# A fused two-layer transformer on one core: new tables for the order in which five engines take their steps

### What is the reference?

```python
x = x + _L0_xattn_ref(_layernorm(x), ctx, ...)  # 16 heads of 8, RMS norm on q and k, softmax, projection
x = x + _L0_ffn_ref(_layernorm(x), ...)         # 128 -> 512 -> 128, rounded weights and activations, conv of 3 taps, silu
x = x + _L1_xattn_ref(_layernorm(x), ctx, ...)  # one head, softmax, output joined with the input, linear 256 -> 128
x = x + _L1_ffn_ref(_layernorm(x), ...)         # 8 experts of width 256, gate softmax, silu(g) * u, down
...
K = max(1, int(S / E * CAPACITY))               # set with S = 512, E = 8, so K = 128: all tokens of a sequence
```

### What does the change do?

All tables of `TURNS` but the first (`n`) and the last (`c`) kind of each engine get another order of their letters. Each new string has as many of each letter as the old one, so every engine issues the same instructions on the same tiles with the same waits, in another interleaving of the stages; nothing else in the kernel changes. Buffers, banks and semaphores are the same. The core of the diff (the other kinds and ACT and SP change in the same manner):

```diff
 TURNS = {
     "pe": {
         "n": "nnnnnnn",
-        "wna": "wnnnaaaaaawaaaaaaaaaanaanwaawaaaawaaaaaanaaaaaaaaaaana",
...
-        "nabdc": ("cbcbacancacacacdacacbdcaacabadnacbbadbccabcancabcnbcaacbcdacaccaacbdabbccabcabccdaccaabcaabccacbaad"
-                  "abcncbcbaadccabcacncaadccnacbcdabcca"),
...
+        "wna": "wnnawwanaaaaanaaaaaaaaaaaaaaaaaaaanwaaaaaaaaaaaanaanaw",
...
+        "nabdc": ("ccbbacaaccadcacacancbdcacaabadancbbadaccacbcncbcbaadccccacbaabcbabdccbacbcadccaabcaaccaaacbbcbac"
+                  "abnbdaancaccacnbacacadcdcacbcadnbcca"),
...
     "dve": {
         "n": "nnnnnnnnnnnnnnnnn",
-        "wna": "wnnnwnnaaaaaaannaaanaaawannannaaanaanaanaanaaaaaaaaaaawaaaanwaaaaaaa",
...
-        "nabdc": ("bbcccadacabdbcaacbbbaccnnacdbcaadababaccbacdcdnbbbdcndacabaacaccnacanbcnacbanbncaccbcaanbccnnacn"
-                  "cnabaabacbandcbcabbbcaanadccbdbbbddnccabcbcacbbacaaaaaccdacbcddbdddacca"),
...
+        "wna": "wnwnnwaannaaanaaaannaaaannnnnaaaaaaannaaaaanaaaaaaaaanaaawaaaaaaaawa",
...
+        "nabdc": ("cbbccadacabcdbacdabcabbcaaanncdbnbccabaaacdbdccbbcadancbcdabccabcacnnaanancbcnacbnccbacnbcanccba"
+                  "abcnbbcaaaannacabbcabncbdadbcadbcabaabdncadaccbcbbccacaaadcdbaddbdcdcca"),
...
     "pool": {
...
-        "nabdc": ("babacccdcbcbccanbaabnabacdnaccbabbcbadaaccccccccaaccdbacccabbcbaabadaccacabbbcacncadcaaancaacbdb"
-                  "dacaccandccaaacbaccandcaccbcaadbccaa"),
...
+        "nabdc": ("cabbbccbdbcbbcccacbaanccabccccaccccaaacaacdabdbanbaaacbacdcnadnabadcbcbcccdacbcaaaaabbbccadacnc"
+                  "cncnbddcccaaccbbbaaaaacacaccaadcaaca"),
```

More of the change, by code:

```diff
@@ L67 @@
         "n": "nnnnnnn",
-        "wna": "wnnnaaaaaawaaaaaaaaaanaanwaawaaaawaaaaaanaaaaaaaaaaana",
-        "nab": "aabaaaababnaaabaanbbabbnnbbaaabababaaabaaanbbabaanbbaaaabaabbaaabaaaaanba",
-        "nabd": "babaaabaaabdbaaaadbndabndbabaanbbbaadabbaaabadnbdbanaabaabanaaaabdadaabbaaabadadaban",
-        "nabdc": ("cbcbacancacacacdacacbdcaacabadnacbbadbccabcancnbcaacbcdacaccaacbdabbccabcabccdaccaabcaabccacbaad"
-                  "abcncbcbaadccabcacncaadccnacbcdabcca"),
[L73 to L76, removed]
+        "wna": "wnnawwanaaaaanaaaaaaaaaaaaaaaaaaaanwaaaaaaaaaaaanaanaw",
+        "nab": "baaanbaaaabababaaanbababnabbanabbabbaaabaaabaaabbaaaanabbabnbbaaanaaaabaa",
+        "nabd": "babdaanbaabaabaaabbdadnabdbbaanbabbabnbaadaadaabbndaaaaanbaaaababadababaaaadbdabdnaa",
+        "nabdc": ("ccbbacaaccadcacacancbdcacaabadancbbadaccacbcncbcbaadccccacbaabcbabdccbacbcadccaabcaaccaaacbbcbac"
+                  "abnbdaancaccacnbacacadcdcacbcadnbcca"),
+        "abdc": ("cadacccacacbabcaaccacbacdcbabdacdaccbabdcaccacaabbcbacbaaacdaccbabbdacccaccbacbaaaccaabbcdacbcac"
+                 "bbdaacacccabcbacadccaccabdcac"),
+        "bdc": "cbccbccccccbddcbccdbcbdbccccbcdcbbccdccbbbcdccccbbbcccbbccbccbdccdbccbccccbccdccdcb",
+        "dc": "cccccccccdcccccdccdccdcccccccccddccccdccccdccccdccccccdccdc",
         "c": "cccccccccccccccccccccccccccccccccccccccccccccccc",
@@ L80 @@
         "n": "nnnnnnn",
[L81 to L89, removed]
+        "wna": "awannwawnaaaaaaaaaaaanaaaaanaaaawaaaawaaaaaaaaaanaaaan",
+        "nab": "anaabbaaabaabaaanbbbabnaaababbabaaaaanbabaabbaababbaababaaanabbnabaaaanaa",
+        "nabd": "badnbbaaaabaaaaabdbdanbabbbaadbndabaaababndaabanadaabaababaaadaabbabaabbaaabandddnaa",
+        "nabdc": ("bcccacbcaaanacacdcdbcacabaadbcaanbcbcdcbaaccanccnbcdaaccccababbccadabcbacccadcacbaabcdcaaaabnbac"
+                  "caccbaaabcacbacbacbaccddnaccccbdcnaa"),
+        "abdc": ("dccccaaacbcaaaaccbcabdaabcdcbaccacbcdaaccadccaabbacacabacdbbaacabcbdcccbdcacaaccabbcacbaabbcadac"
+                 "acaaccbcabbaccbacccdaccacdacb"),
+        "bdc": "cbccbccccdccbcdbcdcbcbcbcdcccbcbdbcdbcbcbcbdccbcbcccbcccbccbccdbccbccbccbccdcbdccdc",
+        "dc": "ccdccccccccdccccdccccccdcccccdcdcdccccccccccdcdcccccccdcccd",
         "c": "cccccccccccccccccccccccccccccccccccccccccccccccc",
@@ L93 @@
         "n": "nnnnnnnnnnnnnnnnn",
-        "wna": "wnnnwnnaaaaaaannaaanaaawannannaaanaanaanaanaaaaaaaaaaawaaaanwaaaaaaa",
[L95 to L98, removed]
-        "nabdc": ("bbcccadacabdbcaacbbbaccnnacdbcaadababaccbacdcdnbbbdcndacabaacaccnacanbcnacbanbncaccbcaanbccnnacn"
-                  "cnabaabacbandcbcabbbcaanadccbdbbbddnccabcbcacbbacaaaaaccdacbcddbdddacca"),
[L101 to L105, removed]
+        "wna": "wnwnnwaannaaanaaaannaaaannnnnaaaaaaannaaaaanaaaaaaaaanaaawaaaaaaaawa",
+        "nab": ("abbaanabbaabbbnabaaabbnaabbbbnanabbnaabaaanabaababaanbbnbnnabnaaabanababbnanbbbbaabbbnaaaabaaaaa"
+                "baan"),
+        "nabd": ("bbdanbbbbabnaaaabbdbaabaabbddabaddbnabanbbndnanaadananabanbnnnbabnanaabaanaaaabbbabababbdbadddab"
+                 "baabaabdaadbaaddbdnadad"),
+        "nabdc": ("cbbccadacabcdbacdabcabbcaaanncdbnbccabaaacdbdccbbcadancbcdabccabcacnnaanancbcnacbnccbacnbcanccba"
+                  "abcnbbcaaaannacabbcabncbdadbcadbcabaabdncadaccbcbbccacaaadcdbaddbdcdcca"),
+        "abdc": ("bcabccadcabcaccbbcdbbacbadabccadbcaaccbadadcbacbcccbaaaadcadaabacabccbaacbbacccabaccbcabacbacabb"
+                 "daadbcbbdcaadacacbabcbdbcccbbbcaaacbccaaadcacddcbddadc"),
+        "bdc": ("bcbcdccdcbbcccdbbbcdbbccbbccddbccbdccdcbcbbcbcbbbcccdbbccbccbbbcccbcbccdcbdbcbbddbcbbccccccccddd"
+                "cdcbcbdd"),
+        "dc": "cccccccddcdccccccdcccccddcdcdccccccddccccccccdccdcdccccccccdddcddcd",
         "c": "cccccccccccccccccccccccccccccccccccccccccccccccc",
@@ L109 @@
         "n": "nnnnnnn",
-        "wna": "wwwnnnaaaaaaaaaaaaawaanaaawanaaanaanaaaaaaaaaaaaaaaaaa",
-        "nab": "aaaaababababbbbbanbaaaaabanbaaaaababanbabaaaaanabbaaabaaanbbaaabababbanna",
-        "nabd": "badbabbbaaanaabbbdnanbaaabadbdabadanaaaadaaabnaanabbnaaadaaaadbaabadbadababdabaababb",
-        "nabdc": ("babacccdcbcbccanbaabnabacdnaccbabbcbadaaccccccccaaccdbacccabbcbaabadaccacabbbcacncadcaaancaacbdb"
-                  "dacaccandccaaacbaccandcaccbcaadbccaa"),
[L115 to L118, removed]
+        "wna": "wwnanaaawaaaaaaanaaanaaaaaaaanaaawawaaaaaaaaanaaaaaaan",
+        "nab": "aaaaaabaaabaanaabaaaanbbabbabbaabaabnbaaaabnnnaaabaabanabaabababbbaaabbba",
+        "nabd": "baadaabnbbnbnaaabbaabaaddaaadabbaaaabdandbbaadaaaaanabadaaaaaaabnbbbanaadbbbbabdabda",
+        "nabdc": ("cabbbccbdbcbbcccacbaanccabccccaccccaaacaacdabdbanbaaacbacdcnadnabadcbcbcccdcacbcaaaaabbbccadacnc"
+                  "cncnbddcccaaccbbbaaaaacacaccaadcaaca"),
+        "abdc": ("acbaccbcaadabccaaabaaababdcaaabcaaabbcaacaccbabcccccccbcaacdacdcacbccccbbabadaddabaaabaacdccccab"
+                 "acbbacaccdabcdbcccacccbccaccd"),
+        "bdc": "bcbcbcbdccbccbcdbbbcdcccccdbccccccccbbccbbccbdcccbdccdcbcccccddbbccccbdccbccdccbcbb",
+        "dc": "cccccccdcccccdccccdccccdccccdccdcdcccdcccccccdccccccccccdcd",
         "c": "cccccccccccccccccccccccccccccccccccccccccccccccc",
@@ L122 @@
         "n": "nnnnnnn",
[L123 to L131, removed]
+        "wna": "awannwawaaaaaanaaaaaanaaaaaanwaaaaanaaaaaaaaaaaaaaanwa",
+        "nab": "aaabaabnabaabbbbaaanbabaaaaabaaaaaababnbbbaaanbbaaabaaabaabbnbbaanabanaaa",
+        "nabd": "badddbabbaabbaaaaaabaaaaadadaabnbdnanbabnbdbabbbaadabbnbaadaaanbaabdaaabaaaabnaaaabd",
+        "nabdc": ("cbdccdaccacbccccaacadbabacbccbbacccbacaaabbadccccadbcdcaaacccaabcbcbccnncacccbaccccabaanaaadncbc"
+                  "aanaaaadaaabbbanbcbdbdabcdccnacaaacc"),
+        "abdc": ("accaaacbbbccccbcbcccbabaaccccddcccbcaacccbabaaaaacbcaaacbaaaaaabccccbdcacaaaabccadcccadbdacdbacd"
+                 "abcabcddcaabccaabcbccacabcadb"),
+        "bdc": "ccbbccdbcccbccdccdcbbcdcbccbccccccbbccbcccdbbcdccbccbcccbccdccbcbcdcbdbccdbcdbccbbc",
+        "dc": "cccccdccccccdcccccccdccccccdcdccdcccccdcdcdcdcccccccccccdcc",
         "c": "cccccccccccccccccccccccccccccccccccccccccccccccc",
```

### What does the profiler show before the change?

The page is one execution under the profiler, slowest core; times in us unless marked ns, Lnnn a source line. Parts: engine busy times, 40 slices in busy tenths (PEclk is TensorE's granted clock), DMA queues, the critical chain, the costliest instruction groups (busy, mean ns, idle before and its releaser), DMA issues.

```text
span 1232.3 us, 27099 instructions
## 1 busy us (share of the span) xinstructions
PE 1095.8 (89%) x9701; PEld 773.0 (63%) x9701; DVE 995.6 (81%) x2728; ACT 827.9 (67%) x1685; POOL 675.9 (55%) x827
## 2 busy tenths in 40 slices
PE   2466577999989899999999999999999999989998
PEld 1233344675757576675767676776767676767776
DVE  3568686988989898989989898989889798867653
ACT  1244455786858686776868686777868686858655
POOL 3202122656573746657573847556574738465775
PEclk9657677999999999999999999999999999999999
DMA  6120212121211212131211213021312203011000
GB/s 205 30 54 20 45 28 61 28 61 39 55 35 30 60 33 48 37 62 38 56 35 34 56 34 64 19 62 38 60 39 44 39 22 60 6 39 26 19 10 9
DMA packets 151395, 53.62 MB, mean 44 GB/s; under 512 B 116832, under 2 KB 150624, under 8 KB 150880
## 3 DMA queue, kind: packets, MB, share of 16 engines
q1 hardware_dynamic: 149248, 47.82, 17.9%
q10 hardware_dynamic: 2016, 4.08, 0.9%
HBM read 24.73 MB, written 4.19 MB: 23 GB/s over the span
## 4 chain that ended last, share of the span: by engine, by line
PE 67%; DVE 9%; SPq 7%; POOL 6%; ACT 5%; issue 3%; DMA 2%; POOLq 0%; DVEq 0%; ACTq 0%
PE py L743 14%; SPq L437 6%; PE pa L594 5%; PE pa L561 4%; PE pg L733 3%; PE pu L733 3%; PE pu L735 3%; PE pg L734 3%; PE pu L734 3%; PE pg L735 3%; PE pa L584 3%; POOL xn L910 3%; PE pb L641 2%; PE pa L601 2%; PE pa L743 2%
## 5 line engine op out<-in xcount | busy, mean ns | idle before, releaser
L951 POOL TENSOR_TENSOR moe<-moe 128x512 f32<-128x512 f32 x256 | 328.1, 1285 | 295.8 <-DVE moe L1296 156.2
L743 PE MATMUL py<-wd_s,moe 128*128 128x128 f32 x1856 | 245.6, 276 | 2.5 <-POOL moe L951 2.0
L743 PEld LDWEIGHTS py<-wd_s,moe 128*128 128x128 f32 x1856 | 232.2, 192 | 19.3 <-issue 2.8
L872 ACT ACTIVATE tg<-pg 128x512 f32<-128x512 f32 x232 | 139.2, 600 | 94.5 <-PE pg L735 94.3
L1144 DVE TENSOR_REDUCE q_st<-pa 128x4 f16<-128x480 f32 x256 | 168.3, 657 | 27.9 <-PE pa L561 27.3
L1296 DVE SCALAR_TENSOR_TENSOR moe<-tg,pg 128x512 f32<-128x512 f32 x232 | 157.5, 679 | 27.3 <-ACT tg L872 26.5
L806 ACT ACTIVATE probs<-pa 120x512 f32<-120x512 f32 x256 | 139.4, 602 | 28.6 <-PE pa L584 28.0
L886 ACT ACTIVATE moe<-pu 128x512 f32<-128x512 f32 x232 | 140.2, 604 | 25.7 <-PE pu L735 23.9
L561 PE MATMUL pa<-kbd,qht 128*128 128x480 f16 x256 | 99.9, 390 | 32.2 <-DVE q_st L1144 24.3
L733 PE MATMUL pg<-x4h,wg_h 128*128 128x512 f16 x232 | 89.2, 385 | 19.6 <-DVE moe L1296 17.9
L910 POOL TENSOR_SCALAR xn<-x,lnm,lnr 128x128 f32<-128x128 f32 x192 | 88.6, 475 | 5.2
(11 more groups left out here) (196 smaller groups left out, 2530.8 us busy)
## 6 DMA issues: line engine op xcount, KB each, us to landing
kbd<-kht SPq DMA_DIRECT2D x512, 3.8 KB
xin<-in_x SPq DMA_DIRECT2D x16, 256.0 KB, 2.8
xres<-in_x SPq DMA_DIRECT2D x16, 256.0 KB, 3.0
out_x<-acc SPq DMA_DIRECT2D x16, 256.0 KB, 3.3
ctxt_a<-in_ctx_t SPq DMA_DIRECT2D x16, 240.0 KB, 2.7
ctxt_b<-in_ctx_t SPq DMA_DIRECT2D x16, 240.0 KB, 3.0
ctxn_b<-in_ctx SPq DMA_DIRECT2D x16, 240.0 KB, 3.8
wd_s<-in_wd ACTq DMA_DIRECT2D x1, 1024.0 KB, 9.8
```

The lines of the kernel that those rows point to most:

```text
L743: mm = pe.matmul(moe_y(g, e)[:, j, :], hu[:, u % 3, j * S:(j + 1) * S], wd_s[:, u, :], start=(half == 0 and j == 0), stop=(half == 1), ski ...
L872: act.activation(tg[:, u % 2, :], moe_bank("g", g, u)[:, :], ACT.Tanh, scale=0.5 / WSCALE).then_inc(tg_done.sem, 1)
L951: pool.tensor_tensor(hu[:, u % 3, :], gw[:, u % 3, :], us[:, u % 3, :], ALU.mult)\
```

### How fast was the old version?

| | before |
|---|---|
| median of 3 | 1236.25 us (1234.33 to 1236.91) |
| the profiled execution | 1234.33 us, its span 1232.3 us |
| mean granted clock of TensorE | 0.950 |
| TensorE matmul busy | 1095.8 us (89%) |
| VectorE busy | 995.6 us (81%) |
| ScalarE busy | 827.9 us (67%) |
| GpSimd busy | 675.9 us (55%) |
| chain that ended last | PE 67%, DVE 9%, SPq 7%, POOL 6%, ACT 5%, issue 3% |

### What did the forecast say?

TensorE was taken to bound the 12 full periods, busy 65.53 of 68.00 us in one. From 1236 us, -2 us for the full periods, with the early mixed stretches called even, gave 1234 us; range 1218 to 1252 us.

### Did it help?

Slower: a run takes 0.63% more time than it did.

| | before | changed |
|---|---|---|
| median of 8 | 1234.76 us | 1242.87 us |
| the profiled execution, its span | 1234.33 us, 1232.3 us | 1241.23 us, 1239.2 us |
| ratio of the times | | 1.0063, 95% interval 1.0046 to 1.0080 |

The account below looks back on a forecast made before the run.

Parts of the forecast that it names:

- -0.2 us each: In the 12 full periods: each moves by -0.2 us, -2 us together, with 0.5 us either way open.
- The way to the other side: In the full period: one displaced step makes TensorE wait for VectorE, 0.8 us in each of 12, ending at 1246 us.
- open terms of 6 and 8 us: Uncertainty either way: 6 us for the full periods (0.5 us each), 8 us for the first two mixed stretches.
- I call that even: First two mixed stretches: delay of group 1 and earlier attention of group 0 called even, 8 us open either way.
- The credit that was set against it: First two mixed stretches: attention of group 0 starts earlier, set against the delay of group 1; no separate size given.
- little to give: In the tail: TensorE is busy 65.40 of 70 us, so there is little to give.

### Why was the prediction wrong?

The forecast was 1234 us, a little faster; the changed kernel took 1242.87 us against 1234.76, 0.63% more. The time lay inside the range of 1218 to 1252 us, on the other side than forecast. The measured cause has three parts, and the largest is that in TensorE's order for the full periods two score maxima (L561, each reduced by VectorE at L1144) now follow each other with no expert matmuls between; they are called the pair here. With that one exchange undone in the changed kernel the ratio to the kernel before fell from 1.0063 (1.0046 to 1.0080) to 1.0020 (1.0004 to 1.0037), about 5 of the 8 us, give or take 3. Other measures of the same pair are smaller: the new full tables alone, which contain it, cost 0.28% (0.06% to 0.49%) or 3.5 us, and in eight traces the twelve full periods together took 2.8 us more on average in the four kernels with the pair (824.67 us) than in the four without it (821.84 us). All of them fit some 3 us.

**The full periods: "-0.2 us each".** This step, the term that made the forecast a gain, failed. As a reading of the undisturbed period it was near: 68.11 us before, 68.03 us after, in which TensorE stays the bound. But not all of the twelve periods are undisturbed, and the extra loss sits in those that are not. These are TensorE rows of the changed kernel in a clean full period:

```profile
498.46 0.36 PE L561 MATMUL pa<-kbd,qht 128*128 128x480 f16 x1 [0.97 <-DVE q_st L1144]
498.46 0.10 PEld L733 LDWEIGHTS pu<-x4h,wu_h 128*128 128x128 f16 x1
498.66 0.38 PE L733 MATMUL pu<-x4h,wu_h 128*128 128x512 f16 x1
498.88 0.38 PE L734 MATMUL pu<-x4l,wu_h 128*128 128x512 f16 x1
```

and the same place in the period from 353.61 to 424.31 us:

```profile
357.56 0.56 PE L561 MATMUL pa<-kbd,qht 128*128 128x480 f16 x1 [0.97 <-DVE q_st L1144]
357.56 0.10 PEld L733 LDWEIGHTS pu<-x4h,wu_h 128*128 128x128 f16 x1
357.91 0.63 PE L733 MATMUL pu<-x4h,wu_h 128*128 128x512 f16 x1
358.34 0.63 PE L734 MATMUL pu<-x4l,wu_h 128*128 128x512 f16 x1
```

Both maxima write one PSUM bank, so the second waits 0.97 us for VectorE to reduce the first. In the kernel before, the up matmuls of expert slice 1 filled that time and left 0.33 us:

```profile
559.86 0.36 PE L561 MATMUL pa<-kbd,qht 128*128 128x480 f16 x1 [0.33 <-DVE q_st L1144]
```

In a clean period the added idle costs nothing: with the exchange undone a clean period is again 68.03 us. The cost comes when the clock falls with it: the starts of the matmuls are then 0.43 us apart (358.34 - 357.91) and not 0.22. The granted clock dropped from its upper level, 2.4 GHz, to the lower one, 1.2 GHz, at 357.2 us, near the end of the 0.97 us wait, and was up again by 361 us; TensorE had also been idle for 1.31 us shortly before, with four matmuls between the two idle pieces. The Trainium skill (TensorE: Matmul & The Clock Gate, Part 1: The HAM clock gate) names the same two effective clocks, 2.4 and 1.2 GHz, and says that activity is what releases the upper one; the doubled spacing behind the idle time agrees. All four executions with the pair show falls in their full periods, six in all, each beginning within the last 0.33 us of such a wait; the four without the pair show none in 48 periods. It is a matter of chance too: the other 42 of the 48 periods with the pair waited 0.97 us there as well (one of them 1.45 us) and kept their clock. Without the six (70.77 us each on average) the periods of both orders are alike, 68.43 us on average with the pair and 68.49 us without, so in these traces the loss of the full periods is that of the falls.

The half clock costs more than its own matmuls. Here is VectorE's quantisation (L1184, L1188) and GpSimd's normalisation (L910) in the clean period:

```profile
501.93 0.91 DVE L1184 TENSOR_SCALAR xn<-xn,sc 128x128 f32<-128x128 f32 x4
502.87 1.09 DVE L1188 TENSOR_SCALAR xn<-xn,am 128x128 f32<-128x128 f32 x4
...
502.11 2.10 POOL L910 TENSOR_SCALAR xn<-x,lnm,lnr 128x128 f32<-128x128 f32 x4
```

and in the disturbed one:

```profile
362.34 2.13 DVE L1184 TENSOR_SCALAR xn<-xn,sc 128x128 f32<-128x128 f32 x4
364.51 1.78 DVE L1188 TENSOR_SCALAR xn<-xn,am 128x128 f32<-128x128 f32 x4
...
361.35 1.81 POOL L910 TENSOR_SCALAR xn<-x,lnm,lnr 128x128 f32<-128x128 f32 x4
366.35 0.66 PE L625 MATMUL pb<-id_f,xn 128*128 128x128 f32 x4 [1.19 <-DVE xn L1188]
```

VectorE begins to reduce the last of the four score maxima 7.36 us into the period and not 6.04 us, its quantisation starts 0.99 us after GpSimd's normalisation instead of 0.18 us before it, and then takes 3.91 us for 2.00. TensorE waits 1.19 us more at L625, and the period ends 2.67 us late (70.70 for 68.03). That the two engines slow each other when they meet is read from these two sets of rows; no run took one of them away. The Trainium skill (SBUF — State Buffer, SBUF: two separate sides) says that the two engines share one pair of ports, which whoever starts first holds for its whole instruction, on VectorE's side for an operation in a two-port mode or with two SBUF inputs. No row shows in which mode VectorE's operation ran; that the slowed engine changes with the order of the starts, VectorE 3.91 us in one case and GpSimd 2.10 us for 1.81 us in the other, agrees.

The fall is one way into this meeting and not the only one. In all 96 full periods of the eight traces the length goes with the moment at which the quantisation starts, counted from the start of that normalisation:

| start of the quantisation | periods | length, us |
|---|---|---|
| 0.44 to 0.16 us before | 56 | 67.95 to 68.33 |
| 0.05 us before to 0.06 us behind | 10 | 68.81 to 69.30 |
| 0.09 to 0.33 us behind | 14 | 68.11 to 68.86 |
| 0.40 to 1.28 us behind | 16 | 70.15 to 71.01 |

Six of the last 16 had the fall. In the other ten TensorE waited 0.60 to 1.55 us ahead of the last maximum for the transfer that writes `kbd`, with either order of the two maxima (six without the pair, one of them in the kernel before, and four with it). With the pair undone one such period took 70.57 us at a start 1.01 us behind and full clock, beside 70.70 us at 0.99 us behind with the fall. By these two periods nearly all of what a fall costs is this meeting.

**The way to the other side.** The prediction named one displaced step that makes TensorE wait for VectorE, at 0.8 us in each of 12 periods, 1246 us. The displaced step was there, and its added wait, 0.97 - 0.33 = 0.64 us, was near that; the time it gave, 1246 us, was nearer to the measured one than the forecast was, partly by luck, as the early and late tables had their share. Its price was not one per period: nothing in a clean period, about 2.7 us in one or two periods of twelve. That wait could have been found beforehand, since the table of the change shows maximum 2 directly behind maximum 1 and the bank they share is in the code. The prediction compared GpSimd's order in the two tables, found it the same, and did not read TensorE's so closely. Its open terms of 6 and 8 us add up to 1220 to 1248 us; the stated range was somewhat wider.

**The ramp: "I call that even".** Also wrong in size. VectorE rounds the weights between the statistics and the moments of group 1's norm, as the prediction read from the table:

```profile
37.45 0.86 DVE L1032 BATCH_NORM_STATS2 stats<-xin 128x6 f32<-128x128 f32 x4
...
41.30 0.43 DVE L1073 TENSOR_SCALAR w_i<-hr 128x512 f16<-128x512 f32 x1
41.76 0.38 DVE L1038 BATCH_NORM_AGGREGATE mv<-stats 128x2 f32<-128x6 f32 x4
```

The moments start at 41.76 us and not at 38.16 us, TensorE's wait for the normalised group is 7.42 us for 4.90, and TensorE takes steps in order, so attention of group 0 stands behind it. The credit that was set against it, an earlier start of that attention, did not cover it. From the first matmul to the x1 of group 2 (the output of its first attention layer) the three kernels with these early tables took 194.92, 196.38 and 196.09 us, the four with the old ones 192.33 to 194.08, on average 195.80 against 193.25: 2.6 us. With the early tables alone new, the kernel took 0.17% more (0.01% to 0.32%). With the moments put first again in the changed kernel, the wait was 4.88 us, the stretch from the first matmul to the x1 of group 0 got 1.9 us shorter (74.39 us for 76.25), and that to the x1 of group 2 took 194.52 us, 1.3 of the 2.6 us less. So this move explains perhaps half of the early loss; it is one execution, and four with the same early tables lay 1.8 us apart. What the rest of the early tables does was not taken apart. TensorE stood at half clock for 133 to 143 us of the early stretch with the new tables and for 120 to 133 us with the old; which of this is cause and which consequence no run shows.

**The tail: "little to give".** It lost some: on average 199.44 us against 198.24 in the traces, behind one stop of 2.9 us for GpSimd's product that was 1.7 us before, with a fall of the clock behind it in three of four traces. The times alone, 0.13% with an interval of -0.03% to 0.30%, don't prove this part.

Together the parts measured one at a time (early, full, late) give 0.17 + 0.28 + 0.13 = 0.58%, beside 0.63% for the whole change. Their intervals overlap, so that the full periods are the largest part rests on the point values and on the exchange undone above. What stays open is what else than the pair the new full tables bring, and how often an execution meets a fall: the traces are single executions, and the pair put alone into the kernel before gave 0.14% with an interval of -0.07% to 0.34%.

### What carries over to other kernels?

When only the order of work changes, read the new order of the busiest engine for two neighbours that need the same PSUM bank with nothing between them: such a stop may look free in the clean period and still cost when the clock falls in it. When single periods come out long, look for two engines whose work meets only when one of them is late; here a delay of 0.4 us or more cost some 2 us. Judge a schedule by all its periods and not by the most frequent one; here 68.03 us beat 68.11 us, and the kernel was slower. In the ramp, where little overlaps, a long job should not stand between the two halves of a latency chain: with 3.6 us of delay on VectorE the stretch from the first matmul to the x1 of group 0 took 76.03 us on average in three traces, beside 74.99 us in the four with the old early tables.

### What was not expected of the hardware?

The granted clock fell in the midst of a stage where matmuls were busy 96% of the time, around idle pieces of 1.31 and 0.97 us. With the same idle pieces it mostly stayed up, so equal code gives periods of 68.03 and of 70.7 us. And a fall that costs TensorE itself 1.48 us of busy time (66.89 us for 65.41) went with a period 2.67 us longer, as the late maximum moved VectorE's quantisation into GpSimd's normalisation (3.91 us for 2.00). The length doesn't simply grow with the delay: a quantisation 0.09 to 0.33 us behind the normalisation gave shorter periods (68.11 to 68.86 us) than one that began within 0.06 us of it (68.81 to 69.30 us), and from 0.40 us on they took over 70 us.
